# Routing kernel: four weights loaded between steps 0 and 1, step 3 loaded behind the first metas, ranks by window sums

## The edit

SyncE loads four of the eight weights ahead of step 1's x and ctx, and then loads step 2 (halves 4 and 5) behind the other four and step 3 (halves 6 and 7) behind the first eight metas; ScalarE loads from half 8 on, no longer held back to slot 17. The sums, bounds, scales and splits of the first weights move to slots 8 to 17. Context chunks are scored two a slot, in slots 2 and 3 of a step. All stages of a tile (gather to scatter) come one slot sooner. The rank within a step was one matmul for the tokens of a row block and one with shifted one-hots for each of eight distances; now VectorE adds up windows of 2, 4 and 8 one-hots, and one matmul takes the sums. The diff is whole but for the definitions of names and tiles.

```diff
@@ -40,16 +40,16 @@
 W_HALF = HC * H
 W_BATCH_E = E // 2
 
-SCORE, ROUTED, RANKED, ENQUEUED, ROWS_AT = 6, 8, 9, 10, 14
+CTX, SCORE, ROUTED, RANKED, ENQUEUED, ROWS_AT = 2, 6, 8, 9, 10, 13
 EARLY = {ROUTED: 8, RANKED: 8, ENQUEUED: 9}
 EARLY_STEPS = 2
-SUMS_AT = (16, 16, 16, 16, 17, 17, 18, 18)
-HIGH_AT = (17, 17, 18, 18, 19, 19, 20, 21)
-PLUS_AT = (17, 17, 17, 17, 18, 18, 19, 19)
-LOW_AT = (18, 18, 19, 19, 19, 19, 20, 21)
-BOUNDS_AT, WIDEST_AT, SCALES_AT = (16, 16), (17, 19), (17, 19)
-HOLD = 17
-GATHER, SQUARE, MIX, NORM, MULTIPLY, FINISH, SCATTER = 23, 26, 31, 32, 34, 35, 36
+SUMS_AT = (8, 8, 8, 8, 16, 16, 16, 16)
+HIGH_AT = (12, 12, 17, 17, 18, 18, 20, 20)
+PLUS_AT = (9, 9, 9, 9, 17, 17, 18, 18)
+LOW_AT = (14, 17, 18, 18, 19, 19, 20, 21)
+BOUNDS_AT, WIDEST_AT, SCALES_AT = (9, 16), (9, 18), (9, 18)
+ACT_LOADS = 8
+GATHER, SQUARE, MIX, NORM, MULTIPLY, FINISH, SCATTER = 22, 25, 30, 31, 33, 34, 35
 STEPS = NG + 5
 
 
@@ -351,8 +355,7 @@
 
         def loads_at(u, used):
 
-            return [m for m in range(IN_BUFS + 1, 2 * NS)
-                    if u == max(used(half_before(m) // 2, half_before(m) % 2) + 1, HOLD + m // 2 - 2)]
+            return [m for m in range(ACT_LOADS, 2 * NS) if u == used(half_before(m) // 2, half_before(m) % 2) + 1]
 
         def rows_before(u):
 
@@ -372,13 +375,21 @@
                 sp.dma_start(gates[:, k, :, :], heads).then_inc(heads_in, 16)
             sp.dma_start(bias[:, :], mlp_bias.partition_broadcast(P)).then_inc(bias_in, 16)
 
+            def alone(semaphore, value):
+                sp.wait_ge(semaphore, value)
+                sp.sem_inc(sp_waited, 1)
+
             def load_ctx(m):
                 k, turn = input_buffer(m)
+                if m > IN_BUFS:
+                    alone(c_scored, 2 * half_before(m) + 2)
                 sp.dma_start(c_first if k == IN_BUFS else c_in[:, k, :, :], ctxT[m // 2, m % 2])\
                     .then_inc(c_loaded[k], 16)
 
             def load_x(m):
                 k, turn = input_buffer(m)
+                if m > IN_BUFS:
+                    alone(x_scored, 2 * half_before(m) + 2)
                 sp.dma_start(x_first if k == IN_BUFS else x_in[:, k, :, :], xT[m // 2, m % 2])\
                     .then_inc(x_loaded[k], 16)
 
@@ -387,17 +398,19 @@
             load_x(0)
             load_x(1)
             sp.dma_start(payload[:, :, :], pay).then_inc(pay_in, 16)
+            for e in range(W_BATCH_E):
+                sp.dma_start(w_stage[e], w_T[e]).then_inc(w_in[e], 16)
             load_ctx(2)
             load_ctx(3)
             load_x(2)
             load_x(3)
-            for e in range(E):
+            for e in range(W_BATCH_E, E):
                 sp.dma_start(w_stage[e], w_T[e]).then_inc(w_in[e], 16)
             sp.dma_start(no_rows[:, :], blank).then_inc(blank_in, 16)
-
-            def alone(semaphore, value):
-                sp.wait_ge(semaphore, value)
-                sp.sem_inc(sp_waited, 1)
+            load_ctx(4)
+            load_ctx(5)
+            load_x(4)
+            load_x(5)
 
             def end_queues():
                 alone(blank_in, 16)
@@ -426,6 +439,11 @@
                 if g == NS - 2:
                     end_queues()
                 fetch_meta(g)
+                if g == 0:
+                    for m in range(6, ACT_LOADS):
+                        load_ctx(m)
+                    for m in range(6, ACT_LOADS):
+                        load_x(m)
             for k in range(RES_BUFS):
                 sp.wait_ge(stored[k], 16 * ((TILES - k + RES_BUFS - 1) // RES_BUFS))
 
@@ -577,7 +595,7 @@
                     weights_sum(e)
                 for e in due(u, HIGH_AT):
                     split_high(e)
-                for m in loads_at(u, lambda s, h: s * TS + 2 * h + 1):
+                for m in loads_at(u, lambda s, h: s * TS + CTX + h):
                     load_ctx(m)
                 for m in loads_at(u, lambda s, h: scored_at(s, 2 * h + 1)):
                     load_x(m)
@@ -679,15 +697,15 @@
                   .then_inc(w_bounded, 1)
 
             def rank_tokens(s):
-                pe.wait_ge(route, at(ROUTE, s, "onehot"))
+                pe.wait_ge(route, at(ROUTE, s, "sums8"))
                 if s > 0:
                     pe.wait_ge(route, at(ROUTE, s - 1, "counts"))
                 pe.wait_ge(enc, at(ENC, s, "col"))
-                for k in range(TS + 1):
-                    last = nc.tensor.matmul(ps_rank.rearrange("p t e -> p (t e)"),
-                                            (ones_b if k else before_b)[:, :],
-                                            onehot_pad[:, TS - k:2 * TS + 1 - k, :].rearrange("p t e -> p (t e)"),
-                                            start=(k == 0), stop=(k == TS))
+                ranks = ps_rank.rearrange("p t e -> p (t e)")
+                nc.tensor.matmul(ranks, before_b[:, :], onehot_pad[:, TS:, :].rearrange("p t e -> p (t e)"),
+                                 start=True, stop=False)
+                last = nc.tensor.matmul(ranks, ones_b[:, :], sums8[:, :, :].rearrange("p t e -> p (t e)"),
+                                        start=False, stop=True)
                 last.then_inc(ranked, 1)
 
             def transpose_onehot(k):
@@ -773,7 +791,7 @@
                         if scored_at(s, c) == u:
                             score(s, c)
                 for c in range(HC):
-                    s = step_at(u, c)
+                    s = step_at(u, CTX + c // 2)
                     if s is not None:
                         score_ctx(s, c)
                 s = step_at(u, SCORE)
@@ -940,6 +960,14 @@
                     dve.wait_ge(ranked, s)
                 tt(onehot, key[:, :, :], best_key[:, :].unsqueeze(2).to_broadcast([P, TS, E]),
                    ALU.is_equal).then_inc(route, 1)
+                routed(s, "onehot")
+                tt(sums2[:, TS:2 * TS, :], onehot, onehot_pad[:, TS - 1:2 * TS - 1, :], ALU.add).then_inc(route, 1)
+                routed(s, "sums2")
+                tt(sums4[:, TS:2 * TS, :], sums2[:, TS:2 * TS, :], sums2[:, TS - 2:2 * TS - 2, :], ALU.add)\
+                    .then_inc(route, 1)
+                routed(s, "sums4")
+                tt(sums8[:, 1:TS + 1, :], sums4[:, TS:2 * TS, :], sums4[:, TS - 4:2 * TS - 4, :], ALU.add)\
+                    .then_inc(route, 1)
 
             def words(s, first, end):
                 return payload[:, s * TS:(s + 1) * TS, first:end].bitcast(FP32)
@@ -1110,7 +1138,7 @@
                     for k, work in enumerate((pick_full, pick_experts, pick_entries, pick_done)):
                         if u == (picks + k if g > 0 else picks):
                             work(g)
-                    if u == TS + ENQUEUED + TS * g + (4 if g > 0 else 9):
+                    if u == TS + ENQUEUED + TS * g + (4 if g > 0 else 8):
                         pick_scales(g)
                 for offset, work in ((SQUARE + 1, onehot_batches), (SQUARE + 3, variances), (SQUARE + 4, x_deltas)):
                     k = half_at(u, offset)
```

More of the change, by code:

```diff
@@ L98 @@
 SPLIT = ["hi", "rest", "mid", "lo", "cleared"]
-ROUTE = ["best", "is_best", "payload", "key", "best_key", "onehot", "rank", "mean_diff", "rank_own", "counts",
+ROUTE = ["best", "is_best", "payload", "key", "best_key", "onehot",
+         "sums2", "sums4", "sums8", "rank", "mean_diff", "rank_own", "counts",
          "mean_sum", "entry_f", "mean_product", "entry", "var"]
@@ L172, in build @@
         onehot = onehot_pad[:, TS:2 * TS, :]
+        sums2 = sb("sums2", [P, 2 * TS + 1, E], BF16)
+        sums4 = sb("sums4", [P, 2 * TS + 1, E], BF16)
+        sums8 = sb("sums8", [P, TS + 1, E], BF16)
         counts = sb("counts", [P, E], FP32)
@@ L796, in _ @@
             nc.vector.memset(onehot_pad[:, :, :], 0.0)
+            for sums in (sums2, sums4, sums8):
+                nc.vector.memset(sums[:, :, :], 0.0)
             nc.vector.memset(enc_tab[:, :], 0.0)
```

## The program it belongs to

```python
# x, ctx: (32, 512, 512) fp32, 16384 tokens; 8 experts; gate_w (8, 512), expert_w (8, 512, 512)
def xattn(decoder_states, encoder_states, mlp_weight, mlp_bias):
    w_enc, w_dec = mlp_weight[0][:512], mlp_weight[0][512:]
    return (decoder_states @ w_dec)[:, :, None] + (encoder_states @ w_enc)[:, None, :] + mlp_bias[0]

def ffn(x, gate_w, expert_w):
    chosen = argmax(einsum('bsh,eh->bse', x, gate_w), axis=-1)
    onehot = one_hot(chosen, 8)
    return x + einsum('bsef,bse->bsf', einsum('bsh,efh->bsef', x, expert_w), onehot)

x = x + xattn(layernorm(x), ctx, mlp_weight, mlp_bias)
x = x + ffn(layernorm(x), gate_w, expert_w)
```

## Where the time went without the edit

| what | value |
|---|---|
| median of 3 runs | 638.12 us (634.83 to 640.49) |
| profiled execution | 636.4 us, span 634.1 us |
| TensorE busy | 557.1 us, 88% |
| VectorE busy | 470.7 us, 74% |
| GpSimd busy | 417.3 us, 66% |
| ScalarE busy | 344.1 us, 54% |
| chain that ended last | PE 75%, DMA 11%, POOL 6% |
| DMA | 145.29 MB, mean 229 GB/s |

### One profiled run, no edit

The page is one execution under the profiler, slowest core; times in us unless marked ns, Lnnn a source line. Parts: engine busy times, 40 slices in busy tenths (PEclk is TensorE's granted clock), DMA queues, the critical chain, the costliest instruction groups (busy, mean ns, idle before and its releaser), DMA issues.

```text
span 634.1 us, 14434 instructions
## 1 busy us (share of the span) xinstructions
PE 557.1 (88%) x3815; PEld 291.7 (46%) x3870; DVE 470.7 (74%) x1422; ACT 344.1 (54%) x671; POOL 417.3 (66%) x404
## 2 busy tenths in 40 slices
PE   4702565999999999999999999999999989999993
PEld 2301232545555555555545554555555545555551
DVE  2367983787878888888878786878787959786761
ACT  1068562555555656565555555555555656666740
POOL 2362555767777777777767777777777777757331
PEclk9955586999999999999999999999999989999998
DMA  8999984887989898989897989786827364443110
GB/s 306 422 339 393 406 315 134 214 282 227 303 208 324 201 321 203 316 213 318 202 306 203 320 203 320 203 290 171 266 66 196 78 198 164 144 117 121 68 74 7
DMA packets 59114, 145.29 MB, mean 229 GB/s; under 512 B 32796, under 2 KB 33180, under 8 KB 49824
## 3 DMA queue, kind: packets, MB, share of 16 engines
q0 software_dynamic: 25776, 67.54, 35.0%
q10 hardware_dynamic: 8064, 58.72, 27.8%
q1 hardware_dynamic: 25200, 18.11, 9.2%
HBM read 112.42 MB, written 35.83 MB: 234 GB/s over the span
## 4 chain that ended last, share of the span: by engine, by line
PE 75%; DMA 11%; POOL 6%; issue 4%; DVE 1%; ACT 1%; SPq 1%; POOLq 0%; ACTq 0%; DVEq 0%
PE ps_mm L739 51%; PE ps_lnT L718 9%; POOL queue L441 5%; PE ps_e L615 5%; DMA meta<-queue 4%; PE ps_x L647 4%; DMA xb<-in_x,meta 4%; PE ps_bcast L710 2%; DMA queue<-payload,entry 2%; PE ps_rows L701 1%; DMA c_in<-in_ctxT 1%; PE ps_route L687 1%; PE ps_x L655 1%; ACT ln L553 1%; DVE res L1090 1%
## 5 line engine op out<-in xcount | busy, mean ns | idle before, releaser
L739 PE MATMUL ps_mm<-w_all,hiT 128*128 x1080 | 324.4, 382 | 0.5
L739 PE MATMUL ps_mm<-w_all,loT 128*128 x540 | 205.8, 381 | 0.0
L454 POOL DMA_INDIRECT xb<-in_x,meta x136 | 147.4, 1084 | 76.4 <-issue 31.5
L561 ACT ACTIVATE hiT<-ps_lnT 128x512 f16<-128x512 f32 x135 | 80.6, 597 | 187.1 <-PE ps_lnT L718 187.1
L460 POOL DMA_INDIRECT out<-res,meta x135 | 136.6, 1012 | 64.2 <-issue 35.4
L441 POOL DMA_INDIRECT queue<-payload,entry x128 | 129.6, 1012 | 67.8 <-issue 35.1
L1090 DVE SCALAR_TENSOR_TENSOR res<-ps_mm,pick_scale,xb 128x512 f32<-128x512 f32 x135 | 101.4, 751 | 92.6 <-PE ps_mm L739 91.0
L739 PEld LDWEIGHTS ps_mm<-w_all,hiT 128*128 128x128 f16 x1080 | 100.0, 98 | 127.2 <-issue 27.1
L531 ACT ACTIVATE junk<-xb,meta 128x512 bf16<-128x512 f32 x136 | 97.0, 713 | 34.2 <-DMA xb<-in_x,meta 30.7
L1076 DVE SCALAR_TENSOR_TENSOR xb<-xb,delta,ps_bcast 128x512 f32<-128x512 f32 x136 | 100.6, 740 | 13.6 <-PE ps_bcast L710 10.7
L553 ACT ACTIVATE ln<-xb,ln_bias,rstd 128x512 f32<-128x512 f32 x135 | 108.3, 802 | 0.0
(11 more groups left out here) (118 smaller groups left out, 423.2 us busy)
## 6 DMA issues: line engine op xcount, KB each, us to landing
c_in<-in_ctxT ACTq DMA_DIRECT2D x28, 1024.0 KB
x_in<-in_xT ACTq DMA_DIRECT2D x28, 1024.0 KB, 8.1
w_all<-in_w_T SPq DMA_DIRECT2D x8, 1024.0 KB, 30.2
c_in<-in_ctxT SPq DMA_DIRECT2D x3, 1024.0 KB
x_in<-in_xT SPq DMA_DIRECT2D x3, 1024.0 KB, 10.9
meta<-queue SPq DMA_DIRECT2D x136, 3.0 KB, 3.3
xb<-in_x,meta POOLq DMA_INDIRECT x136, 6.9
out<-res,meta POOLq DMA_INDIRECT x135
```

The costliest lines, as they stand in the source:

```text
L454: pool.indirect_dma_start(xb[:, n % X_BUFS, :], None, x_rows, bass.IndirectOffsetOnAxis(ap=meta[:, n, 0:1].bitcast(U32), axis=0), bounds_c ...
L561: nc.scalar.activation(hiT[:, n % 2, :], ps_lnT[:, :], ACT.Copy).then_inc(hi_set, 1)
L739: last = nc.tensor.matmul(ps_mm[:, n % 2, :], lhs[:, n % 2, xs], w[:, bass.ds(e, 1), here].rearrange("p a h -> p (a h)"), start=(k == 0), ...
```

## On the chip

Run time went up by 2.7%.

| kernel | median | runs | ratio to the kernel before |
|---|---|---|---|
| before | 638.05 us (634.83 to 640.49) | 4 | |
| after | 656.01 us (651.90 to 657.83) | 4 | 1.0268 (95%: 1.0220 to 1.0317) |

A forecast was written before the change was run, and what follows sets the result against it. TensorE was taken as the limit from about 104 us on. The sum 638.1 - 5 (start) - 2.7 (ranks) + 1.5 (scoring) came near 632 us; 631.0 was predicted, 8 times in 10 between 622 and 638.

The forecast's parts named there:

- From about 104 us on, TensorE is the limit: Full stage: TensorE, busy 39.55 of 40 us from 120 to 160, limits; gains lie only before 104 us and in rank matmuls.
- The tile a slot sooner costs 1.5 us of scoring left to the full stage: Start of the full stage: tiles a slot sooner leave about 1.5 us of step 4's scoring to it, added to the time.
- the sentence on how the forecast might fail, at 640 us: Start: loads of steps 3 and 4 slow gathers and entries, the last link ends at 104 or later; lost slack, 640 us.
- The metas land at 66 to 68: Start: first metas, sent at 61 to 65 us with little traffic beside them, land by 66 to 68, some 13 us earlier.
- Enqueue and landing follow unchanged: Start: after eight gathers end near 78 us, step 2's enqueue and landing take as before; TensorE flows from near 99, 5 us gained.
- The four weights ahead of step 1 delay its enqueue to 45 to 55 us: Start: 4 MB of weights take 10.5 us; step 1's enqueue starts near 45 instead of 34.7, ends near 55, lands near 60.
- The ranks save 0.2 us a step: Each step: seven of nine small rank matmuls go, perhaps 0.2 of 0.46 us, in 13 steps 2.7 us back.

## Review

### Why the prediction was wrong

The forecast was 631 us, between 622 and 638; the kernel took 656.0, and 2.7% more than before.

**The main cause** is that all stages of a tile come a slot sooner. With only that undone the changed kernel fell from 1.0268 to 1.0011 of the time before. With the tiles sooner a gather waits for its meta on GpSimd, 14.6 us from 130 to 600 us where it had been 0.3; TensorE waits 15.8 us for normalised tiles from 125 to 480 us, and 3.5 with the tiles put back; and GpSimd's share of the chain that ended last went from 6 to 26%, TensorE's from 75 to 32. GpSimd has little time to make a wait up: its 24 indirect DMAs a step take 31.5 us, in steps that take 31.6 to 32.3 us without stalls. The second cause is step 3's loads behind the first metas. With them back on ScalarE the ratio fell from 1.0268 to 1.0121, and with the tiles a slot back from 1.0011 to 0.9897. That these two parts make the loss is shown by undoing them; how the sooner tiles turn into lost time is in part argued.

Step by step:

- *"From about 104 us on, TensorE is the limit", so nothing else is to be looked at there.* This step failed, and with it the forecast. TensorE was busy 39.55 of 40 us (and 97.8% from 300 to 600 us, a little less densely), but GpSimd, at 66% by the page, was next to full: the 0.30 us of "issue" before each of its indirect DMAs is not counted as busy. That its list is full in the shortened step is shown by four tiny memsets a tile, 0.07 us more on GpSimd alone, on the changed kernel with both harmful parts undone: 0.9897 became 1.0026, with intervals apart. The Trainium skill, Perfetto Trace Analysis, section Identifying the Most-Contended Engine, takes the occupancy of GpSimd as a fair measure of how near it is to its limit. By these traces it is not, in a list of short indirect DMAs: 66% by the page, 31.5 of 32.3 us with the gaps.
- *The tile a slot sooner costs 1.5 us of scoring left to the full stage.* Wrong by nearly an order of magnitude beside the other parts. The lost slack was named only in the sentence on how the forecast might fail, at 640 us. On the kernel before the sooner tiles cost 0.6%; in the changed kernel with step 3's loads put back they cost 2.2 points (1.0121 against 0.9897), some 14 us. Four kernels with sooner tiles were timed: the one before with nothing else changed, and the changed one with step 3's loads on ScalarE as it is, with one context chunk a slot, and with nine rank matmuls. Their steps without stalls take 32.29, 32.1, 32.07 and 31.80 us, and their ratios are 1.006, 1.012, 1.011 and 1.010: what the other parts save in a step does not reach the end. That fits a GpSimd that sets the time. But these steps leave it 0.3 to 0.8 us of slack each, not the 0.1 us of the step of 31.58, and the extra work on GpSimd was tried only with the tiles not sooner, so this remains an argument. Two waits of TensorE on VectorE were tried as rivals, for the window sums (2.4 us from 125 to 480 us after) and for the one-hots of batches (3.2): with one chunk a slot, or with nine rank matmuls, they went or nearly went, and the ratio stayed at 1.011 and 1.010.
- *The metas land at 66 to 68, "only a little beside them".* The meta that GpSimd waited for did come sooner, at 66.7, in 1.87 us. Eight gathers ended at 80.8 (forecast 78) and step 2's enqueue started at 81.1. This part held. The price of a gather was misread, though: the 1.3 to 1.9 us were put down to the loads. In every trace the indirect DMAs of over 1.6 us, 45 in all, overlapped VectorE's split of a weight, and the gathers from 73.3 us on, without a split, took 1.0 us with the DMA engines 94 to 100% busy.
- *"Enqueue and landing follow unchanged", TensorE flows from near 99.* This step failed. The landing of step 2's entries took 11.02 us instead of 4.14 and that of the next meta 5.49 instead of 1.57, since step 3's 4 MB had waited behind the first metas (8 GB/s from 60 to 65 us) and ran over them. TensorE flowed from 112.9. With the loads issued by ScalarE as soon as a buffer was free, the landings took 7.45 and 2.63 us and TensorE flowed from 106.0. The Trainium skill, DMA: Bandwidth & Descriptors, section Issuing engines are not separate DMA queues, says that DMAs of the scalar, sync and gpsimd engines end up on the same 16 DMA engines and interleave. The trace agrees: entries that GpSimd sends land 2.7 times later under the loads of SyncE and ScalarE. The forecast had worked out the bytes ahead of the metas and not those behind them.
- *The four weights ahead of step 1 delay its enqueue to 45 to 55 us and cost nothing in the end.* It ran from 46.8 to 63.1, longer than forecast, as the change also moved VectorE's weight splits to this time: single enqueues took 4.18, 3.06 and 1.96 us, the last with the DMA engines at 8 GB/s. Still it cost nothing that shows: step 2's enqueue began 1.4 us sooner than before. (The enqueues of the kernel before end at 44.7 us and not at 43.5, as the last of the sixteen starts at 43.76; nothing hangs on it.)
- *The ranks save 0.2 us a step.* Right: a step without stalls of the kernel with sooner tiles, one chunk a slot and two rank matmuls takes 32.07 us, before 32.30, hence 0.23. With nine matmuls put back in the kernel with two chunks a slot it takes 31.80 instead of the 31.58 without sooner tiles, hence 0.22.
- *Two context chunks a slot had no term in the sum.* With the tiles not sooner they save 0.5 us a step, more than the ranks: 31.58 us with both, 32.07 with the ranks alone. Before, the four slots with one chunk each took some 3.92 us against 3.24 of an empty one; two slots with two chunks take 4.35, which is 2.22 us for the four chunks instead of 2.72.

### What to carry to other kernels

Before calling one engine the limit, lay out each other engine's list for one period with the gaps between its instructions: an engine at 66% busy can be full, and a wait that it can't make up is then passed on. Pulling consumers a slot nearer to their producers bought nothing in this full stage, and it cost time once the other parts had shortened the step. When a large load is moved behind a small, latency-critical transfer, ask which latency-critical transfer comes next, for the load will now run over that one. And when an instruction takes longer than its neighbours, look at what all other engines did at that time before blaming the load that happens to be there.

### What the runs showed of the hardware

- Before every indirect DMA on GpSimd 0.30 us pass that no engine's busy time counts, and small work fits into them: two memsets of 0.17 us together put the next gather 0.02 us later, four of 0.22 us together 0.07 us.
- An indirect DMA of GpSimd, usually 0.97 to 1.05 us on the engine, took up to 4.18 us there when it overlapped a certain instruction of VectorE, the split of a weight (128x2048, fp32 in and fp16 out, 2.34 us). In the eleven traces all 45 indirect DMAs of over 1.6 us overlapped such a split, and some that did took only 0.98 to 1.5 us; none of some 900 others that ran with the DMA engines full took more than 1.43 us. So full DMA engines slow the landings (11.02 against 4.14 us) and not the issuing list. That the split causes it rests on this coincidence; no run took the splits away.
- Going over from a tile's work to scoring and back costs TensorE some 0.12 us each time, an estimate from slot lengths: 2.72 against 2.22 us for four chunks in four and in two slots, at full clock, divided by the four crossings that go.
